# Bank order, score sigmoid, GpSimd's wait and the last down product of a fused Mamba and expert block

## The diff under test

Of the halves, those from the eleventh on go through banks 0, 6, 5, 4, 7, 1 instead of 0, 1, 5, 3, 6, 4, 7, so bank 3 is free after the seventh half. The three gate and up pairs become (5, 4), (7, 1), (0, 6), and each of the first three steps waits for the last half of its gate's bank ahead of the gate product and for that of its up's bank ahead of the up product. ScalarE rounds the second sequence's expert input ahead of half 9's silu, loads the sigmoid's table right after half 9, takes the sigmoid, and only then copies the residual; the silu of half 10 comes behind the silu table's reload. VectorE takes half 10 behind `best_two`. GpSimd's wait for rw_ready moves from its first h_lo to its first low part of block 16's weights. The residual is turned straight into bank 3, as the start of the sum, without x2T. The last block's down product is made in two column halves in two other banks, while ScalarE copies the sum of the 45 others to SBUF; VectorE adds the two.

```diff
--- before.py
+++ after.py
@@ -48,7 +48,7 @@
 ROUTED = 14
 SHARED, SHARED_DOWN = 2, 15
 LATE = 14
-X2T_AT = 4
+X2_AT = 4
 HIGH, LOW, DOWN = 1, 2, 4
 NA = ROUTED + 1
 NT = 5
@@ -62,7 +62,7 @@
 PICK = 32
 STAY_WARM = (1, 2)
 WARM = 11
-HALF_BANK = [(4, 7, 3, 6)[i % 4] for i in range(10)] + [(0, 1, 5, 3, 6, 4, 7)[i % 7] for i in range(14)]
+HALF_BANK = [(4, 7, 3, 6)[i % 4] for i in range(10)] + [(0, 6, 5, 4, 7, 1)[i % 6] for i in range(14)]
 LOWEST = -3.0e38
 
 TAPS = (((3, 2), (1, 0)), ((2, 3), (0, 1)))
@@ -184,7 +184,7 @@
         scores, choice, masked, repl, wsel = (cut(BT, E) for _ in range(5))
         assert used[0] <= at_mix + U * NHD * LB
         h_t = [cut(TB) for _ in range(NT)]
-        x2T, ob = cut(TB), cut(TB)
+        ob = cut(TB)
         g8_t, grepl = cut(BT, NG), cut(BT, NG)
         four, two, one = (cut(2 * BT * NG, n) for n in (4, 2, 1))
         mid2, mid1, gs = cut(BT * NG, 2), cut(BT * NG, 1), cut(BT * NG, 1)
@@ -208,10 +208,11 @@
         dt_ps = bank[1][:, 0:L].rearrange("p (j n) -> p j n", j=JT)
         mo_ps = (bank[0][:, L:L + C], bank[5][:, 0:C])
         spread_ps = (bank[7], bank[6])
-        x3_ps, logit_ps, rw_ps, x2_ps = (bank[2][:, L:2 * L], bank[5][:, 0:L]), bank[2], bank[2], bank[2]
+        x3_ps, logit_ps, rw_ps = (bank[2][:, L:2 * L], bank[5][:, 0:L]), bank[2], bank[2]
 
         half_ps = [bank[b] for b in HALF_BANK]
-        gate_ps, up_ps, down_ps = (bank[5], bank[1], bank[7]), (bank[0], bank[4], bank[6]), bank[3]
+        gate_ps, up_ps, down_ps = (bank[5], bank[7], bank[0]), (bank[4], bank[1], bank[6]), bank[3]
+        last_ps = [b[(NC - 3 - SPLIT) % NF][:, 0:L] for b in (gate_ps, up_ps)]
 
 
         x_in = [sem(f"x_in{s}") for s in range(S)]
@@ -238,9 +239,9 @@
             sem(n) for n in ("y_ready", "y2_ready", "ysq_ready", "ssq_ready", "msq_ready", "rms_ready",
                              "out_ready", "x2_half", "x2_ready", "x2_kept"))
 
-        stat2_ready, mv2_ready, rs2_half, rs2_ready, x3_ready, x3T_ready, x3hi_ready, x3lo_ready, x2T_ready, x2T_copied = (
+        stat2_ready, mv2_ready, rs2_half, rs2_ready, x3_ready, x3T_ready, x3hi_ready, x3lo_ready, last_done, sum_kept = (
             sem(n) for n in ("stat2_ready", "mv2_ready", "rs2_half", "rs2_ready", "x3_ready", "x3T_ready", "x3hi_ready",
-                             "x3lo_ready", "x2T_ready", "x2T_copied"))
+                             "x3lo_ready", "last_done", "sum_kept"))
         logits_ready, scores_ready, route_link, rw_ready, rwT_ready = (
             sem(n) for n in ("logits_ready", "scores_ready", "route_link", "rw_ready", "rwT_ready"))
         duel_done = sem("duel_done")
@@ -436,8 +437,6 @@
             low_parts(LOWS[5])
 
             def hidden_low(q):
-                if q == 0:
-                    pool.wait_ge(rw_ready, 1)
                 pool.wait_ge(hhi_ready, q + 1)
                 if q >= NH:
                     pool.wait_ge(down_done, q - NH + 1)
@@ -446,6 +445,8 @@
 
             for e in STEPS:
                 for i in splits_at(e):
+                    if i == EARLY:
+                        pool.wait_ge(rw_ready, 1)
                     low_part(i)
                 for p in due(e, LOW):
                     if p < NC - 1:
@@ -575,6 +576,7 @@
                 act.wait_ge(logits_ready, S)
                 act.activation(scores[:, :, :], logit_ps[:, 0:BT * E].rearrange("p (a b) -> p a b", a=BT),
                                ACT.Sigmoid).then_inc(scores_ready, 1)
+                keep_x2(1)
                 act.wait_ge(blank_ready, 3)
                 act.activation(blank[:, 0:1], still[:, 0:1], ACT.Silu).then_inc(blank_ready, 1)
 
@@ -584,6 +586,8 @@
             keep_x2(0)
             high_parts(4)
             for i in range(SPLIT):
+                if i == 9:
+                    experts_high(1)
                 half_silu(i)
                 if i == 0:
                     squares(2)
@@ -592,9 +596,6 @@
                 if i < 7:
                     high_parts(1)
                 if i == 9:
-                    experts_high(1)
-                    keep_x2(1)
-                if i == 10:
                     score_sigmoid()
 
             for e in STEPS:
@@ -618,10 +619,10 @@
                     if p >= NH:
                         act.wait_ge(down_done, p - NH + 1)
                     act.activation(h_hi[p % NH][:, :], a_t[p] if p < SC else h_t[p % NT], ACT.Copy).then_inc(hhi_ready, 1)
-                if e == X2T_AT + 1:
-                    act.wait_ge(x2T_ready, 1)
-                    act.activation(x2T, x2_ps[:, :], ACT.Copy).then_inc(x2T_copied, 1)
-
+
+            act.wait_ge(down_done, NC - 1)
+            for s in range(S):
+                act.activation(ob[:, s * L:s * L + L], down_ps[:, s * L:s * L + L], ACT.Copy).then_inc(sum_kept, 1)
             act.wait_ge(ob_ready, S)
             act.dma_start(out_d[:, L:TB], ob[:, L:TB]).then_inc(out_sent, 16)
 
@@ -932,11 +933,10 @@
             norm(1)
             half_hidden(7)
             half_hidden(8)
+            experts_low(1)
             half_hidden(9)
-            experts_low(1)
-            half_hidden(10)
             best_two()
-            half_hiddens(11, SPLIT)
+            half_hiddens(10, SPLIT)
 
             def hidden_low(q):
                 dve.wait_ge(hhi_ready, q + 1)
@@ -967,11 +967,11 @@
                     tt(h_t[p % NT], a_t[p % NA], rw_ps[:, :], ALU.mult).then_inc(h_ready, 1)
                 if late(e):
                     hidden(e)
-            dve.wait_ge(down_done, NC)
-            dve.wait_ge(x2T_copied, 1)
             for s in range(S):
                 own = slice(s * L, s * L + L)
-                tt(ob[:, own], down_ps[:, own], x2T[:, own], ALU.add).then_inc(ob_ready, 1)
+                dve.wait_ge(sum_kept, s + 1)
+                dve.wait_ge(last_done, s + 1)
+                tt(ob[:, own], last_ps[s], ob[:, own], ALU.add).then_inc(ob_ready, 1)
 
         @block.tensor
         def _(pe):
@@ -1230,13 +1230,30 @@
 
             def weights_turned():
                 pe.wait_ge(rw_ready, 1)
-                pe.wait_ge(x2T_copied, 1)
+                pe.wait_ge(scores_ready, 1)
                 for t in range(BT):
                     ins = pe.transpose(rw_ps[:, t * P:t * P + P], rw[:, t, :, :].rearrange("p r e -> p (r e)"), ident)
                 ins.then_inc(rwT_ready, 1)
 
+            def residual_turned():
+                pe.wait_ge(x2_kept, S)
+                for t in range(BT):
+                    pe.matmul(down_ps[:, t * P:t * P + P], x2[:, t, :], ident, start=t == 0, stop=False, is_transpose=True)
+
+            def last_down(p):
+                for s in range(S):
+                    own = slice(s * L, s * L + L)
+                    wk, hi, lo = w_of(2, p), h_hi[p % NH][:, own], h_lo[p % NH][:, own]
+                    pe.wait_ge(hhi_ready, p + 1)
+                    pe.matmul(last_ps[s], wk[1], hi, start=True, stop=False)
+                    pe.matmul(last_ps[s], wk[0], hi, start=False, stop=False)
+                    pe.wait_ge(lov_ready, lows_of_vector(p))
+                    pe.matmul(last_ps[s], wk[0], lo, start=False, stop=True).then_inc(last_done, 1)
+
             for e in STEPS:
                 f = e - SPLIT
+                if e == X2_AT:
+                    residual_turned()
                 if f < 0:
                     half_step(SPLIT + e)
                 elif e < NC:
@@ -1245,18 +1262,17 @@
                         pe.wait_ge(s_ready, f - NF + 1)
                         pe.wait_ge(a_ready, f - NF + 1)
                     else:
-                        pe.wait_ge(half_a, last_half(HALVES, ((5, 0), (1, 4), (7, 6))[f]) + 1)
+                        pe.wait_ge(half_a, last_half(HALVES, ((5,), (7,), (0,))[f]) + 1)
                     three(gate_ps[f % NF][:, :], w_of(0, e), x3_hi[:, :], x3_lo[:, :], True, True).then_inc(gate_ready, 1)
                     if e == ROUTED:
                         weights_turned()
+                    if f < NF:
+                        pe.wait_ge(half_a, last_half(HALVES, ((4,), (1,), (6,))[f]) + 1)
                     three(up_ps[f % NF][:, :], w_of(1, e), x3_hi[:, :], x3_lo[:, :], True, True).then_inc(up_ready, 1)
-                if e == X2T_AT:
-                    pe.wait_ge(scores_ready, 1)
-                    pe.wait_ge(x2_kept, S)
-                    for t in range(BT):
-                        ins = pe.transpose(x2_ps[:, t * P:t * P + P], x2[:, t, :], ident)
-                    ins.then_inc(x2T_ready, 1)
                 for p in [p for p in range(NC) if downed(p) == e]:
+                    if p == NC - 1:
+                        last_down(p)
+                        continue
                     wk, hi, lo = w_of(2, p), h_hi[p % NH][:, :], h_lo[p % NH][:, :]
                     if p >= NC - ENDING:
                         pe.wait_ge(hhi_ready, p + 1)
@@ -1264,15 +1280,12 @@
                         pe.wait_ge(lop_ready, p + 1)
                         if p >= SC:
```

(9 more changed lines are left out.)

## The computation

```python
x = L0_attn_x                                    # 16 sequences x 256 tokens x 128
x = x + mamba_both_ways(layernorm(x))            # two Mamba2 blocks, forward and reversed, then op_w
x = x + moe(layernorm(x))

def moe(x):                                      # H = 128, I = 88, E = 64, top 8 of 64 experts
    scores = sigmoid(x @ gate_w.T)
    choice = scores + gate_bias                  # 8 groups of 8; the sum of a group's best two ranks it
    masked = where(group is one of the best 4, choice, 0)
    rw = 2.5 * scores / sum(scores)              # at the 8 best of masked, 0 elsewhere
    routed = sum over e of rw[:, e] * (silu(x @ Wg[e].T) * (x @ Wu[e].T)) @ Wd[e].T
    shared = (silu(x @ Sg.T) * (x @ Su.T)) @ Sd.T
    return routed + shared
```

## Where the time went without the edit

| | |
|---|---|
| time, median of 3 runs | 140.04 us (138.16 to 140.83) |
| profiled execution, its own time | 138.23 us |
| its span on the slowest core | 136.5 us (cores 135.9 to 136.5) |
| TensorE busy | 130.2 us, 95% |
| VectorE / ScalarE / GpSimd busy | 117.4 / 94.8 / 94.7 us |
| TensorE in 66 to 131 us of the span | busy throughout, waits for nobody |
| granted TensorE clock | 0.995 to 1.000 on all cores |

### Profiler output for the unedited kernel

The page is one execution under the profiler, slowest core; times in us unless marked ns, Lnnn a source line. Parts: engine busy times, 40 slices in busy tenths (PEclk is TensorE's granted clock), DMA queues, the critical chain, the costliest instruction groups (busy, mean ns, idle before and its releaser), DMA issues.

```text
span 136.5 us, 2557 instructions; the slowest of 8 cores (135.9 to 136.5 us)
## 1 busy us (share of the span) xinstructions
PE 130.2 (95%) x704; PEld 108.3 (79%) x704; DVE 117.4 (86%) x277; ACT 94.8 (69%) x202; POOL 94.7 (69%) x130
## 2 busy tenths in 40 slices
PE   7899999999998999999999999999999999999990
PEld 5566869778996998788888888888888888888870
DVE  1882997979678599999999999999999999998652
ACT  0489866384976967878967967877697687755630
POOL 4577574539779400099999879879978979975460
PEclk9999999999999999999999999999999999999999
DMA  4699840403734620004533312430441200000002
GB/s 82 146 281 198 253 125 7 115 0 82 158 111 115 164 71 0 0 2 115 115 115 115 113 28 96 115 97 20 115 115 26 95 0 0 0 2 5 2 0 77
DMA packets 6078, 11.19 MB, mean 82 GB/s; under 512 B 1200, under 2 KB 2992, under 8 KB 6064
## 3 DMA queue, kind: packets, MB, share of 16 engines
q1 hardware_dynamic: 5072, 9.97, 27.7%
q10 hardware_dynamic: 992, 1.05, 2.5%
HBM read 10.76 MB, written 0.26 MB: 81 GB/s over the span
## 4 chain that ended last, share of the span: by engine, by line
PE 80%; DVE 11%; DMA 3%; ACT 3%; issue 1%; POOL 1%; DVEq 0%; ACTq 0%
PE bank L1012 13%; PE bank L1014 12%; PE bank L1013 12%; PE bank L1275 8%; PE bank L1269 8%; PE bank L1270 8%; PE bank L1023 4%; PE bank L1024 4%; DMA arena<-in_x 3%; DVE arena L776 3%; PE bank L1115 2%; PE bank L1106 1%; PE bank L1051 1%; ACT L574 1%; PE bank L1036 1%; PE bank L1088 1%
## 5 line engine op out<-in xcount | busy, mean ns | idle before, releaser
L397 POOL TENSOR_TENSOR w_lo<-w_stage,w_hi 128x384 fp32r<-128x384 f32 (+1 forms) x46 | 47.8, 1049 | 11.8 <-ACT w_hi L478 10.9
L445 POOL TENSOR_TENSOR h_lo<-arena,h_hi 128x208 fp32r<-128x208 f32 (+1 forms) x45 | 33.3, 754 | 16.4 <-DVE arena L887 12.2
L1012 PE MATMUL bank<-x_hi,w_lo 128*128 128x512 f32 (+1 forms) x114 | 40.7, 357 | 0.5 <-ACT arena L553 0.2
L1013 PE MATMUL bank<-x_hi,w_hi 128*128 128x512 f32 (+1 forms) x114 | 39.4, 346 | 0.0
L1014 PE MATMUL bank<-x_lo,w_hi 128*128 128x512 f32 (+1 forms) x114 | 39.4, 346 | 0.0
L620 ACT ACTIVATE h_hi<-arena 128x512 fp32r<-128x512 f32 x46 | 28.4, 630 | 11.6 <-DVE arena L967 10.7
L967 DVE TENSOR_TENSOR arena<-arena,bank 128x512 f32<-128x512 f32 x44 | 28.9, 676 | 0.2
L946 DVE TENSOR_TENSOR h_lo<-arena,h_hi 128x304 fp32r<-128x304 f32 (+1 forms) x39 | 26.6, 704 | 0.7 <-ACT h_hi L620 0.7
L1012 PEld LDWEIGHTS bank<-x_hi,w_lo 128*128 128x128 f32 x114 | 21.5, 189 | 4.3 <-issue 1.3
L612 ACT ACTIVATE arena<-bank 128x512 f32<-128x512 f32 x34 | 20.1, 590 | 6.9 <-PE bank L1014 6.7
L901 DVE TENSOR_TENSOR arena<-bank,arena 128x512 f32<-128x512 f32 x34 | 23.0, 680 | 1.6 <-PE bank L1014 1.6
(11 more groups left out here) (156 smaller groups left out, 158.7 us busy)
## 6 DMA issues: line engine op xcount, KB each, us to landing
w_stage<-in_wall SPq DMA_DIRECT2D x22, 384.0 KB, 3.3
arena<-in_wc SPq DMA_DIRECT2D x2, 192.0 KB, 6.9
arena<-in_wc ACTq DMA_DIRECT2D x1, 384.0 KB, 7.4
arena<-in_wc ACTq DMA_DIRECT2D x1, 256.0 KB, 6.5
w_stage<-in_wall SPq DMA_DIRECT2D x1, 224.0 KB, 4.6
arena<-in_x SPq DMA_DIRECT2D x1, 128.0 KB, 2.9
arena<-in_x ACTq DMA_DIRECT2D x1, 128.0 KB, 3.9
arena<-in_wc ACTq DMA_DIRECT2D x1, 128.0 KB, 6.1
```

What stands on the lines that cost most here:

```text
L397: pool.tensor_tensor(parts(w_lo[:, at], i), parts(staged(i), i), parts(w_hi[:, at].bitcast(F32), i), ALU.subtract).then_inc(wlo_ready, 1)
L445: pool.tensor_tensor(h_lo[q % NH][:, own], h[:, own], h_hi[q % NH][:, own].bitcast(F32), ALU.subtract).then_inc(lop_ready, 1)
L1012: pe.matmul(o, wk[1], hi, start=first, stop=False)
L1013: pe.matmul(o, wk[0], hi, start=False, stop=False)
```

## Measured

New time over old: 0.9938, so faster.

| | before | after |
|---|---|---|
| time, median of 22 runs | 139.31 us (138.01 to 141.44) | 137.53 us (137.29 to 141.83) |
| ratio of the comparable runs | 1 | 0.9938, 95% interval 0.9913 to 0.9963 |
| profiled execution, its own time | 138.23 us | 138.79 us |
| its span on the slowest core; median core | 136.5; 136.3 us | 137.1; 135.4 us |

In 12 of the 22 executions before and 8 of the 22 after the time is 1 to 5 us above the lowest, with single cores late, so the medians differ by more than the change is worth; the ratio compares only executions within 1.5% of the fastest. 0.9938 of the lowest time before, 138.01 us, is 0.86 us less. The profiled execution of after is such a case at the front: core 0 turns the second sequence's rows at 44.30 us, core 5 at 42.51, and all that follows keeps its distance.

What follows compares the result with a forecast made beforehand. The prediction took TensorE, 95% busy, to bound the kernel, and summed 0.65 us before the down products and 0.3 us at the end to about 1 us of 138.2 to 140.0. It forecast 138.6 us, range 136.9 to 139.9.

Steps and rivals of the forecast that it cites:

- the sum of 0.95 us: Whole kernel: 0.65 us before the down products plus 0.3 us at the end, called about 1 us, 0.7%.
- the stop behind the residual's copy: TensorE at 44.15 us: the matmul waiting for the residual's copy loses 0.4 us, and the new bank order has no such wait.
- the first full-width step's: TensorE at 54.69 us: the wait for half 19's release, about 0.4 us, goes when its own bank's release is asked for.
- The routing weights as the next limit: Before rw is turned: rw_ready comes only 0.2 us earlier, and TensorE, 0.8 us ahead, stops for it.
- The term of 0.65 us for this stage: TensorE up to the turn of the routing weights: 0.65 us gained, with VectorE setting the pace behind the two stops.
- GpSimd "nothing": GpSimd's first two h_lo, 2.16 us, move from 57.95 us into its idle time; TensorE waits for none, so nothing counted.
- The danger named: Routing: GpSimd's moved h_lo slow VectorE beside them, rw_ready comes 1.5 us later, and the time is 140.5 us.
- The end: Behind the last matmul: first half's add under the second half's product gains about 0.3 us, ScalarE's copy of the sum coming first.

## Review

### Why the prediction was right, and where its steps missed

**The outcome.** 0.6% faster, ratio 0.9938 (0.9913 to 0.9963), where 0.7% was forecast; the time of 137.53 us lies in the range of 136.9 to 139.9. The direction and the size were right. The way there was only half right. Of the sum of 0.95 us the traces give back 0.85, and 0.1 of that is no effect of the change: the output's transfers took 2.34 us in the profiled execution of before, and 2.23 in two other kernels with the same end. That the sum came so close is in part luck: stops counted before the first full-width matmul paid 0.15 us instead of 0.8, stops behind it that had no term paid 0.32, and GpSimd's move, counted as nothing, is what kept the 0.46 us of the stage.

**The main cause.** TensorE bounds the kernel, and it starts the long stretch of down products 0.46 us earlier, counted from the turn of the second sequence's rows (17.69 us against 18.15 on all cores). It does so since, with the new banks and the gate's wait parted from the up product's, the first three full-width steps ask ahead of their gate products for 19, 21 and 23 finished halves, where they asked for 20, 23 and 24. Putting the late counts back made this stretch 18.07 us, so they account for 0.38 of the 0.46 us. It keeps the 0.46 us since GpSimd's h_lo of the two shared blocks now come before the routing weights: with GpSimd's wait put back, TensorE stopped at the down product of block 2, the next stretch went from 72.00 to 72.45 us, and all but 0.01 of the 0.46 us was lost. The banks and waits alone, on the kernel before, brought VectorE's last instruction to 91.27 us behind that turn, against 91.21 before; together with GpSimd's moved wait to 90.76. The rest of the gain is the end: with the last block's product in whole width the time to the end is 0.30 us longer (92.98 against 92.68).

**TensorE's stops before 60 us: right that they are the lever, wrong about which.** The prediction counted 0.4 us for the stop behind the residual's copy and 0.4 us for the first full-width step's. Both are gone, yet up to the first full-width matmul only 0.15 us came (11.75 us against 11.90), for it overlooked that the new bank order makes a stop of its own. Half 10, of 24 numbered from 0, goes behind `best_two`, its bank is the one that half 16 takes, and TensorE lost 0.67 us there (1.02 us from the turn of the residual to the next matmul, 0.35 before). With the old order on ScalarE and VectorE this stop moves to half 17, which then waits for half 11, and costs 0.30 us. The prediction also put the first full-width step's stop down to a bank that isn't its own; half 19 was in its own gate's bank, and the wait goes because the new order puts an earlier half last on that bank. And it didn't list the stop of the second full-width step, which waited for the release of half 22, the 23rd. From the first full-width matmul to the turn of the routing weights it took 3.75 us before and 3.43 after, and 3.76 with the late counts back.

**The routing weights as the next limit: half right.** The prediction had them 0.2 us earlier and TensorE stopping for them. `best_two` did start 0.44 us earlier and half 10 took 0.36 back, so they came 0.08 us earlier, and TensorE did not wait. Its 0.65 us also rests on a slack that it doesn't name: before, the weights were ready at 57.87 us and turned at 58.44, 0.57 us later. With weights 0.08 us earlier, and turned 0.05 us behind their end, as TensorE did where it met them, the most that this stage could give was 0.60 us (an estimate from these rows); the turn came 0.48 us earlier, as TensorE was not there sooner, and the first down product 0.46. The term of 0.65 us for this stage was mis-sized; it measured 0.46. The weights were a limit close by: with the old order on ScalarE and VectorE TensorE ran into them (turned at 57.62, ready at 57.57), and reached the first down product after the same 17.69 us. The sigmoid's table ahead of half 10 is thus worth nothing in time.

On that table: the load took 1.28 us, began 0.02 us behind the instruction ahead of it (43.23 + 0.38 = 43.61, then 43.63), and ScalarE's next one began 0.02 us behind the load (43.63 + 1.28 = 44.91, then 44.93). The Trainium skill, in "ScalarE: Activation LUTs", What ACT_TABLE_LOAD costs, has about 1283 ns for the load, which agrees, and about 1380 ns of drain beside it, which these rows don't show; the measurement decides.

**GpSimd "nothing": wrong.** The prediction read from the profile that TensorE waits for nothing of GpSimd's, and took the move as free of effect. That says that the wait was not met, not how far off it was. Before, GpSimd's h_lo of block 2 began at 65.41 us and took 0.56, so it was done at 65.97, and TensorE began the down product of block 2 at 66.38: 0.41 us to spare, less than the 0.46 us that TensorE was to gain. With the banks and waits alone this h_lo also took 0.79 us instead of 0.56; there VectorE's own h_lo ran beside it (from 65.06 to 65.54 us), which it didn't before. That the one makes the other longer was not tested. TensorE began that product 0.36 us late and the matmul behind it another 0.11 late, and the stretch grew by 0.53 us, more than was gained.

The danger named, that GpSimd slows VectorE's routing, did not come: from `best_two` to the weights it took 57.51 - 45.51 = 12.00 us with GpSimd's h_lo beside it, and 12.01 with GpSimd's wait put back, so that it stood idle there. The 11.64 us of before (57.87 - 46.23) are shorter by 0.36, which is half 10, now in that stretch.

**The end: right.** 0.3 us was forecast. VectorE's last instruction ends 0.24 us earlier behind the first down product, and with the last product in whole width the end is 0.30 us later, 0.26 of it ahead of the transfers. As forecast, ScalarE's copy sets when the adds start, not TensorE: VectorE waited 0.61 us for it.

**What stays open.** How much the six-bank order brings apart from the waits was not tried; the waits put back account for 0.38 of 0.46 us. The old bank order can't be had under the new order on ScalarE: there half 11 would wait for the residual's copy, the copy comes behind the sigmoid of scores that TensorE makes behind half 11, and neither would ever go on. That the residual is turned straight into bank 3 was not tried by itself; banks, waits and GpSimd's moved wait gave the whole gain ahead of the end without it.

### What to carry to other kernels

When the bounding engine gains time, look up for each producer how long before its use it is done, not only whether it was waited for: here one had 0.41 us to spare and the gain was 0.46. A wait on the last of several releases is worth splitting by buffer, and a change that gives a buffer up later is to be charged at the work that takes this buffer next. And parts of a change may be worth nothing alone and their full sum together: test the enabling part with the part that it enables.

### What was not expected of the hardware

Single cores reach the routing stage some microseconds late, at a granted clock of 1.000 too. TensorE began to turn the second sequence's rows at 44.30 us on one core and at 42.18 on another of the profiled execution of after. In that of the kernel with the late counts put back it was 45.19 and 42.33; the late core's granted clock was 0.90 and 0.93 in the first two stretches of 10 us and 1.00 from 20 us on. The stretches from that point to VectorE's last instruction repeat on all cores of an execution within some 0.05 us. Timed differences of half a microsecond need such an anchor in the trace; 23 timed executions of four of the kernels did not decide them.
